# Two layers of attention and experts on one core: padding transfers one per job, a row copy in front of a root, one sequence's rows on two engines

## The diff under test

The nine padding transfers of a layer are issued one (layer 0, before the loads of jobs 10 to 18) or two (layer 1, behind the row loads of jobs 7 to 11) per job, where they stood in one block after the loads of job 11 (layer 0) or 7 (layer 1). In attention 1 ScalarE issues `copy_x1` in front of `root_heads`, where it stood behind `roots()`. In attention 0 the second half of the last sequence's normed rows is computed by VectorE, not ScalarE, and TensorE waits for both halves before it transposes the first.

```diff
-            def pad_routed(n):
-                sp.wait_ge(s(f"table{n}"), 2 - n)
-                sp.wait_ge(s("zeroed"), 1)
-                for e in range(E):
+            def pad_routed(n, e):
+                if e == 0:
+                    sp.wait_ge(s(f"table{n}"), 2 - n)
+                    sp.wait_ge(s("zeroed"), 1)
+                if e < E:
                     row = sp.value_load(padrow[n][0:1, e:e + 1], min_val=0, max_val=DUMMY - ROWS)
-                    sp.dma_start(xs[n][at(row, ROWS), :].rearrange("(a p) d -> p a d", p=P), pads[:, :, :])\
-                        .then_inc(s(f"pads{n}"), 16)
-                sp.dma_start(xs[n][DUMMY:DUMMY + ROWS, :].rearrange("(a p) d -> p a d", p=P), pads[:, :, :])\
-                    .then_inc(s(f"pads{n}"), 16)
+                    rows = xs[n][at(row, ROWS), :]
+                else:
+                    rows = xs[n][DUMMY:DUMMY + ROWS, :]
+                sp.dma_start(rows.rearrange("(a p) d -> p a d", p=P), pads[:, :, :]).then_inc(s(f"pads{n}"), 16)
...
-                def load_group(i):
+                def load_group(i, beside=None):
                     for m in range(UNROLL):
+                        if beside is not None:
+                            beside(UNROLL * i + m)
...
+            def pad_beside(job):
+                if 10 <= job <= 10 + E:
+                    pad_routed(0, job - 10)
             for i in range(EARLY // UNROLL):
-                load_group(i)
-                if i == 2:
-                    pad_routed(0)
+                load_group(i, pad_beside)
...
             for i in range(LEAD[1]):
                 for m in range(UNROLL):
-                    load_rows(1, i, m, X1_SHARED + ROWS * (UNROLL * i + m))
-                if i == 1:
-                    pad_routed(1)
+                    job = UNROLL * i + m
+                    load_rows(1, i, m, X1_SHARED + ROWS * job)
+                    for e in range(2 * (job - 7), 2 * (job - 7) + 2):
+                        if 0 <= e <= E:
+                            pad_routed(1, e)
...
# ScalarE, rows2(half) of attention 0
+                    if i == SEQS and half == 1:
+                        return
...
# ScalarE, a step of attention 1
+                    stage(7, copy_x1)
                     stage(5, root_heads)
                     stage(2, copy_q)
                     roots()
-                    stage(7, copy_x1)
...
# VectorE, end of a pass of attention 0
                     v.tensor_copy(scale2[:, i % 2, :], rs[:, 0, T:2 * T]).then_inc(s("a0_rs2"), 1)
+                    for t in range(4, T) if i == SEQS - 1 else ():
+                        last = v.tensor_scalar(xn2[:, turn + t, 1:D + 1], X[:, T * i + t, :], mv[:, T + t, 0:1],
+                                               rs[:, 0, T + t:T + t + 1], ALU.subtract, ALU.mult)
+                        if t == T - 1:
+                            last.then_inc(s("a0_ln2"), 1)
...
# TensorE, flip_x2 of attention 0
-                        pe.wait_ge(s("a0_ln2"), 2 * (i - 1) + half + 1)
+                        pe.wait_ge(s("a0_ln2"), 2 * (i - 1) + (half + 1 if i < SEQS else 2))
```

## What the kernel has to compute

```python
x = x + attn0(layernorm(x))   # linear attention, 16 heads of 8: softmax-like kernels of q and k, kv summed over keys
x = x + ffn0(layernorm(x))    # top 2 of 8 experts, gated: (a * sigmoid(b)) @ Wo.T + bo, 2*256 hidden columns
x = x + attn1(layernorm(x))   # 16 heads; rms norm and rotation of q and k per head:
                              # pattern = square(scores / 8) * causal; z = pattern @ v; x + z @ Wo.T
x = x + ffn1(layernorm(x))    # a shared expert and the top 2 of 8, gelu, 512 hidden columns
```

## Baseline

| | |
|---|---|
| median of 3 runs | 1449.09 us (1446.67 to 1457.07) |
| profiled execution | 1448.69 us, span 1446.6 us |
| busy share: TensorE (PE), VectorE (DVE), ScalarE (ACT), GpSimd (POOL) | 86%, 65%, 52%, 49% |
| mean granted clock of TensorE | 0.943 |
| 300 to 360 us, within expert layer 0 | PE 45.5 us, DVE 24.6, ACT 12.6, POOL 35.3; clock 0.89 |
| 700 to 900 us, within attention 1 | PE 179.4 us, DVE 179.5, ACT 167.2, POOL 123.2; clock 0.99 |
| 1040 to 1100 us, start of expert layer 1 | PE 55.3 us, DVE 22.6, ACT 25.9, POOL 23.5; clock 0.95 |

### Profiler output for the unedited kernel

The page is one execution under the profiler, slowest core; times in us unless marked ns, Lnnn a source line. Parts: engine busy times, 40 slices in busy tenths (PEclk is TensorE's granted clock), DMA queues, the critical chain, the costliest instruction groups (busy, mean ns, idle before and its releaser), DMA issues.

```text
span 1446.6 us, 40448 instructions
## 1 busy us (share of the span) xinstructions
PE 1237.9 (86%) x13472; PEld 1013.4 (70%) x13472; DVE 933.9 (65%) x3879; ACT 747.1 (52%) x2288; POOL 710.8 (49%) x679
## 2 busy tenths in 40 slices
PE   3787787568999938998988989888699999999997
PEld 1565566458899916666666666666589999999987
DVE  6888887534555668998988989887432222222278
ACT  1443443212233228888888888887444444444443
POOL 1044555674666623334665656664643555555400
PEclk9999887698999958999999999999799999999999
DMA  4001111355666610111111111111255877777565
GB/s 140 28 27 34 38 41 41 104 152 162 189 184 182 163 48 10 31 28 36 48 47 47 46 46 47 47 32 30 75 144 160 231 227 227 229 228 224 161 190 167
DMA packets 147652, 155.17 MB, mean 107 GB/s; under 512 B 19719, under 2 KB 120337, under 8 KB 147496
## 3 DMA queue, kind: packets, MB, share of 16 engines
q1 hardware_dynamic: 130088, 119.30, 30.3%
q0 software_dynamic: 17408, 33.87, 6.8%
HBM read 108.47 MB, written 46.70 MB: 107 GB/s over the span
## 4 chain that ended last, share of the span: by engine, by line
PE 50%; DVE 21%; ACT 10%; issue 7%; DVEq 5%; POOL 3%; DMA 2%; SPq 2%; POOLq 0%; ACTq 0%
PE bank L1450 17%; PE bank L1462 14%; PE bank L1614 3%; PE bank L1634 3%; ACT queriesT L832 3%; PE bank L1628 3%; PE bank L1434 2%; POOL xs L616 2%; DVE X L1159 1%; PE bank L1499 1%; DVE xn L967 1%; PE bank L1646 1%; POOL ys L628 1%; DVEq L1327 1%; DVE qk L980 1%
## 5 line engine op out<-in xcount | busy, mean ns | idle before, releaser
L628 POOL DMA_INDIRECT ys<-YT,spot x288 | 283.1, 983 | 228.9 <-DVE YT L1065 149.9
L1450 PE MATMUL bank<-XC,WT 128*128 128x256 f32 x1152 | 277.7, 385 | 2.9 <-DVE XC L1098 2.9
L648 POOL TENSOR_SCALAR_AFFINE_SELECT score<-score 128x2048 f32<-128x2048 f32 x64 | 145.3, 2270 | 206.9 <-DVE xn L1214 105.2
L1450 PEld LDWEIGHTS bank<-XC,WT 128*128 128x128 f32 x1152 | 211.1, 193 | 27.2 <-DVE XC L1098 3.8
L616 POOL DMA_INDIRECT xs<-xn,idx x128 | 123.1, 961 | 167.7 <-DVE idx L357 129.1
L694 ACT ACTIVATE HT<-bank,WT 128x256 f32<-128x256 f32 x288 | 120.7, 470 | 148.0 <-PE bank L1450 146.2
L1065 DVE TENSOR_TENSOR YT<-bank,BT 128x256 f32<-128x256 f32 x144 | 60.4, 419 | 201.0 <-PE bank L1462 200.7
L692 ACT ACTIVATE SG<-bank,WT 128x256 f32<-128x256 f32 x144 | 60.4, 470 | 178.1 <-PE bank L1450 178.1
L662 POOL DMA_INDIRECT xs<-xn,idx x128 | 126.3, 986 | 34.1 <-issue 31.5
L1462 PEld LDWEIGHTS bank<-WT,HT 128*128 128x128 f32 x1152 | 139.9, 192 | 3.7
L1462 PE MATMUL bank<-WT,HT 128*128 128x128 f32 x1152 | 140.2, 275 | 0.0
(11 more groups left out here) (241 smaller groups left out, 2663.4 us busy)
## 6 DMA issues: line engine op xcount, KB each, us to landing
WT<-w_exp SPq DMA_DIRECT2D x72, 514.5 KB, 3.3
XT<-xs SPq DMA_DIRECT2D x144, 130.0 KB, 2.4
WT<-w_exp SPq DMA_DIRECT2D x72, 258.5 KB, 2.7
got<-ys SPq DMA_DIRECT2D x64, 128.0 KB, 2.8
BT<-b_out SPq DMA_DIRECT2D x73, 64.0 KB, 3.4
ys<-YT,spot POOLq DMA_INDIRECT x288, 2.9
X<-x_in SPq DMA_DIRECT2D x8, 512.0 KB, 4.1
xs<-xn,idx POOLq DMA_INDIRECT x256, 2.4
```

Source lines behind the costliest of these rows:

```text
L628: g.indirect_dma_start(ys[n], bass.IndirectOffsetOnAxis(spot[m][:, a_:a_ + 1], 0), YT[m][:, a_, :], None, bounds_check=2 * TOKENS - 1, oob ...
L648: g.affine_select(out=all_scores, in_=all_scores, compare_op=ALU.is_ge, fill=0.0, base=0, pattern=[[0, H], [1, P]], channel_multiplier=-1)\
L1450: last = pe.matmul(hp[:, c, :], own[:, P * cc:P * (cc + 1)], XC[u], start=True, stop=True)
```

## A guess before measuring

Bounds: the sync queue's padding block in early expert-layer-0 jobs, the ScalarE-TensorE round in attention 1, GpSimd's scatters at the last sequence. Terms 6.5, 2, 6.5 and 0 sum to 15 us off 1449: 1434 us, between 1423 and 1447.

## Timing with the edit

Faster: a run takes 1.0% less time than it did.

The changed kernel takes 1437.22 us (median of 11 runs, 1433.44 to 1444.93) where the kernel before, measured beside it, takes 1455.45 (1446.67 to 1459.88). The ratio is 0.990, with a 95% interval of 0.9878 to 0.9922: about 14.5 us less (11 to 18 by the interval; the two medians by themselves are 18.2 us apart, and single executions of one kernel spread over 11 to 13 us). The profiled execution took 1434.32 us, its span is 1432.5 us, against 1446.6 before.

A forecast was written before the change was run, and what follows sets the result against it.

The forecast's parts named there:

- the paddings of expert layer 0: First expert layer, before job 12's rows: spreading the padding block removes TensorE's 9.22 us wait, less 2 to 3; counted 6.5 us.
- The paddings of expert layer 1: Second expert layer: the padding block precedes 4.64 us of waiting for rows, TensorE idles under 5 us; counted 2 us.
- The step that failed: Second attention: row copy before the heads' root takes the other root's 0.18 us off the chain; 6.5 us over 64 tiles.
- The rival in the prediction: Second attention: later heads' root stalls VectorE in most tiles, 11 us; with padding delays about 1458 us; no separate chance given.
- The last sequence's rows: Half of ScalarE's 3.19 us of rows to VectorE: routing about 1.5 us earlier, but GpSimd's scatters hold the chain; 0 us.

## Afterwards

### Why the prediction was right, and where only its sum was

1437.2 us were measured and 1434 forecast. The sum was 15 us; the ratio of the measured times makes it 14.5, and the profiled executions differ by 14.1. Of the terms of the sum, two were too small and one was wrong.

- **The main cause** of the gain is the paddings of expert layer 0. Nine of them stood in the sync queue ahead of job 12's rows, and TensorE waited 9.2 us for these. With this part alone the kernel took 1445.0 us against 1454.1 (ratio 0.9929, 0.9905 to 0.9952), of the 0.990 that the whole change gives. The prediction counted 6.5 us: 9.2 less 2 to 3 for rows that come late behind a padding. The loss was sized rightly (2.2 us by the transposes of jobs 14 to 17), but the forecast left out the low clock behind the long wait: 4 us at a granted clock of 0.53, which had cost 1.6 us. It also took the whole wait to go, and 2.5 us of idle time stayed; yet job 12 starts 8.4 us earlier, since job 11's matmuls had run at a granted clock of 0.61 within the time in which job 12's rows were late. The layer gave 8.3 us, and 8.8 in the run of this part alone. The Trainium skill, "TensorE: Matmul & The Clock Gate", section "What's actually happening", says that an idle array falls back to 1.2 GHz; the trace agrees, with 0.53 behind the 9.2 us wait and 1.00 in its place once the wait was 2.5 us.

- **The paddings of expert layer 1** were counted at 2 us from a chain that showed 4.64 us of waiting for rows. TensorE's own wait was 2.86 us, it is gone, and the layer is 3.1 us shorter, in the full change and with this part and the last sequence's rows alone. The term was right in kind and 1 us too small in these pairs; the layer took 403.6 to 406.3 us in the four profiles with the block and 401.7 in the two without, so a count of 2 us is at the low end of what the block cost.

- **The step that failed** is the one on the second attention: "the 0.18 us of the other root leave the chain in tiles that go this way", counted at 6.5 us for 64 tiles. With the copy moved alone the kernel was not faster (ratio 1.0023, 1.0001 to 1.0044), and a tile went from 7.36 to 7.34 us. What was left out is what the copy was moved in front of. `copy_q` writes the two outputs for TensorE's shift matmuls, then the queries, and last the keys, and the score matmuls need the keys. The row copy's 0.17 us in front of `copy_q` makes the key copy later by as much, and the scores started 0.25 us behind the end of the key copy (46 and 48 of 64 tiles in the two profiles of this order), where they had started 0.10 us behind the end of the row copy. Before, the key copy ended at 803.02 and the scores began at 803.47, so at 0.25 us behind it this way had 0.20 us to spare, and the move used up 0.17 of them; 0.03 us of the tile's way to the scores was gained, 2.60 for 2.63 us. With the copy behind `copy_q` instead, the key copy kept its place, and a tile fell to 7.19 us. Why the scores start 0.25 us behind the one copy and 0.10 behind the other is not shown; in three of the first tiles they start 0.14 us behind the key copy.

  A rival to this account is that the shift matmuls held the scores back: TensorE has them ahead of the scores, they too became later by 0.17 us, and in an ordinary tile they end 0.24 us before the scores. No run moved them alone. But where they ended later, the scores did not: in six tiles of the changed kernel they ended only 0.05 to 0.18 us before, and the scores still came 0.25 us behind the key copy. The Trainium skill, "PSUM — Partial Sum Buffer", section "Engine vs sequencer instructions", says that matmuls start and complete in program order; in all the traces here the scores indeed start behind the start of the shifts.

- The rival in the prediction, that VectorE's in-order stream would eat the gain because the heads' root comes later, was not the reason in ordinary tiles: in four such tiles on end of the changed kernel (799 to 829 us) the chain goes from TensorE to ScalarE and back and never through VectorE, and what the tile gained (0.02 us) is what its way to the scores gained. The run with the copy behind `copy_q` does not speak to this rival, because there the heads' root keeps its place. The other tiles did not gain with that order, and the chain goes through VectorE there; that this is what bounds them was not tested by itself. It took 3.5 us off the 64 tiles between two profiles, not 64 times 0.18, and the times of whole executions do not show a gain beyond their interval (ratio 0.9976, 0.9947 to 1.0005).

- **The last sequence's rows** were counted at 0, because the chain goes through GpSimd's scatters there, and that is what came: with them and the paddings of expert layer 1 alone it took 251.5 us from the scatters' start to the layer's end, and 251.4 before. But the reason was only half as stated: the prediction had the routing 1.5 us earlier, and it was 0.26. ScalarE's rows took 1.65 us, not 3.19. But TensorE had begun to transpose the first half 1.70 us after ScalarE began its rows, while ScalarE was at the second half; with both halves done at that time, it begins at 1.71 us, no earlier, and only the second half's transposes move up.

So the total was met in part by luck, because errors cancel: by the two profiles the paddings gave 2.9 us more than was counted (11.4 for 8.5), the attention's tiles 5.6 us less (0.9 for 6.5), and 1.8 us came in two stretches that no part of the sum spoke of.

### What to carry to other kernels

A block of transfers that nobody waits for soon, issued in an in-order queue, delays by its whole length the one that is needed next. Put one at a time between the loads, it cost a quarter of that in later waits here (2.2 of 9.2 us), and a long wait taken from TensorE gave back the low clock behind it too (1.6 us).

Before an instruction is moved forward in an engine's stream, look at what it is moved in front of. The chain shows the way that ended last; the way next to it may have a fifth of a microsecond to spare, and the move itself uses it up. Moving it behind the instructions that release the other engine kept that spare time here and took 0.17 us off an ordinary tile.

### What the runs showed of the hardware

In attention 1 the tile at the boundary of two sequences takes either about 9 or about 10.5 us, in the same kernel and from one sequence to the next (the last boundary aside, with 11.6 to 11.9 in all). The long ones are a dip of TensorE's clock. This is one, in the kernel whose only change is the row copy ahead of the heads' root, as one stretch (columns: length, busy time of PE, PEld, DVE, ACT, POOL with their counts, granted clock, DMA share, GB/s):

```profile
795.00:803.00 8.00, 7.14 (x134) 4.91 (x135) 7.26 (x33) 5.74 (x20) 5.43 (x5) 0.79 0.23 55
```

and its score matmuls there, from the timeline:

```profile
795.52 1.16 PE L1664 MATMUL bank<-qT,K 128*128 128x128 f32 x8 [1.55 <-ACT y L829]
797.02 2.09 PE L1614 MATMUL bank<-queriesT,keysT 32*128 32x512 f32 x8 [0.34 <-ACT keysT L769]
```

They take 2.09 us where they take 1.14 in other tiles, after a stretch in which TensorE was busy for 2.85 of 5 us (790 to 795 us). Between 560 and 1000 us, in each of the six profiles, the clock fell to the lower level in exactly the long boundary tiles and in the last one, and nowhere else. But the short ones have the same gap in front: in the 5 us from `zT` on TensorE was busy for 2.8 to 3.0 us in both kinds. So the gap is there each time, and the dip is not; none to four were found. Between two profiles with the same order on ScalarE the stage took 467.0 us with none and 470.3 with three.

The first 100 us differ too. At a granted clock of 0.97 there, the first scatter of sequence 6 comes at 255 to 256 us; in the two executions that had 0.91 and 0.89 it comes at 261. Identical code ran in all of them, so 5 us of the spread of single times come from ahead of the change. Both effects are of the size of what was to be told apart, and only lengths between rows of one stage, or ratios with an interval, could do it.
